# Four in-order queues of a tile pipeline in a new order, its constants made in later turns, and unread matrix products around two stage ends

## The diff under test

The second stage is written as one function for each work, and each engine has a list of (work, lag) that gives its order in a turn, as the first stage has. The arithmetic on the tiles is as before; the waits are on the semaphores of the new works. The constants of the routing are made in turns 1 to 4 and not before the first tile. TensorE gets matmuls of the identity and `wvt` whose result nobody reads (`busy`): 12 in the last two tiles' turns of the first stage, 5 ahead of the second stage and 10 in each of its first three turns, one at each of four places for each of the last three tiles, and 28 behind its last product.

```diff
+def busy(pe, m, bank, n):
+
+    for _ in range(n):
+        pe.matmul(bank[:, 0:CH], m.ident[:, :], m.wvt[:, 0, :], start=True, stop=True)
...
-            in_turn([(w_of, 3), (mixes, 2), (prepare(0), 0), (l1, 4), (l4, 5), (kT_of, 6), (hT_of, 1),
-                     (prepare(1), 0), (l2, 4), (l5, 5), (y_of, 6), (l3, 4), (v_of, 3), (m_of, 1), (kv_of, 6), (l0, 3),
-                     (d_of, 2), (r_and_k, 2), (prepare(2), 0)], TILES)
+            def keep_busy(t):
+                if t >= TILES - 2:
+                    pe.wait_ge(*D("xf2", TILES - 1))
+                    busy(pe, m, xbank[0], 2)
+
+            in_turn([(w_of, 3), (mixes, 2), (prepare(0), 0), (l1, 4), (l4, 5), (kT_of, 6), (keep_busy, 6), (hT_of, 1),
+                     (prepare(1), 0), (l2, 4), (l5, 5), (keep_busy, 6), (y_of, 6), (keep_busy, 6), (l3, 4), (v_of, 3),
+                     (m_of, 1), (kv_of, 6), (l0, 3), (d_of, 2), (r_and_k, 2), (prepare(2), 0)], TILES)
...
+            in_turn([(x2b_of, 5), (rstd1_of, 3), (vh_of, 1), (rh_of, 1), (ve2_of, 6), (rstd2_of, 6), (send, 7),
+                     (xb_of, 0), (x1b_of, 1), (ve0_of, 1), (ve1_of, 2), (rstd0_of, 1), (constants, 0)], TILES)
...
-            def route(t, slot, turn):
-                yield 7
-                dve.wait_ge(*BD("x3", t))
-                norm(RD, 2, x3[slot][:, :], m.mod[1][:, 4, :], t)
-                yield 9
-                dve.wait_ge(*RP("rstd", t))
-                dve.wait_ge(*RD("xm", t))
...
+            def stats2_of(t):
+                dve.wait_ge(*D("x3", t))
+                dve.bn_stats(stats[2][:, :], x3[t % S][:, :]).then_inc(D["st2"], 1)
+
+            def aggr2_of(t):
+                if t:
+                    dve.wait_ge(*PL("ve2", t - 1))
+                dve.wait_ge(*D("st2", t))
+                dve.bn_aggr(mv[2][:, :], stats[2][:, :]).then_inc(D["ag2"], 1)
...
+            def h4_of(t):
+                dve.wait_ge(*PL("rs2", t))
+                dve.wait_ge(*D("xm2", t))
...
-            unrolled_pipeline(in_order(heads, ffn, value, masked, train, route, pick, settle), TILES, S)
...
+            def constants(t):
+                if t == 1:
+                    then(dve.tensor_copy(masks[:, 0, :], m.earlier[:, :]))
+                    then(dve.tensor_copy(masks[:, 1, :], m.later[:, :]))
+                if t == 2:
+                    dve.wait_ge(prepared, 2)
...
+            in_turn([(x1_of, 1), (stats0_of, 1), (aggr0_of, 1), (stats1_of, 2), (aggr1_of, 2), (t3_of, 5), (p_of, 3),
+                     (logits_of, 6), (inverse_of, 3), (x3_of, 5), (pick, 6), (diff_of, 4), (s2_of, 0), (xhat_of, 1),
+                     (xm1_of, 2), (h_of, 2), (stats2_of, 5), (aggr2_of, 5), (yn_of, 0), (settle, 6), (xm2_of, 5),
+                     (h4_of, 5), (t2_of, 1), (x2_of, 1), (t1_of, 0), (constants, 0)], TILES)
...
+            in_turn([(power2_of, 4), (es_of, 5), (h2T_of, 2), (inverse2_of, 4), (power3_of, 4), (ynT_of, 1),
+                     (inverse3_of, 4), (h3T_of, 3), (power4_of, 4), (power5_of, 4), (h4T_of, 6), (w_of, 5),
+                     (inverse4_of, 4), (power1_of, 3), (inverse5_of, 4), (sq_of, 0), (settle, 6),
+                     (inverse1_of, 3)], TILES)
...
-            pe.wait_ge(constants, 15)
-            unrolled_pipeline(in_order(heads, ffn, value, gram, inverse, train, route, settle), TILES, S)
+            def keep_busy(n):
+                def work(t):
+                    if t <= 2:
+                        busy(pe, m, upbank, n)
+                return work
+
+            def keep_busy_late(t):
+                if t >= TILES - 3:
+                    busy(pe, m, hbank, 1)
+
+            busy(pe, m, upbank, 5)
+            in_turn([(settle, 6), (update1_of, 3), (square2_of, 3), (err_of, 4), (square3_of, 3), (h2T_of, 1),
+                     (keep_busy(2), 0), (y_of, 4), (keep_busy_late, 5), (h3T_of, 2), (keep_busy(1), 0),
+                     (update2_of, 3), (f_of, 1), (keep_busy(3), 0), (ynT_of, 0), (keep_busy(1), 0), (square4_of, 3),
+                     (update3_of, 3), (z_of, 0), (keep_busy(3), 0), (h4T_of, 5), (keep_busy_late, 5), (square5_of, 3),
+                     (update4_of, 3), (dw_of, 4), (gram_of, 2), (logits_of, 5), (keep_busy_late, 5), (update5_of, 3),
+                     (square1_of, 2), (xw_of, 3), (keep_busy_late, 5)], TILES)
...
             last.then_inc(CE["gb"], 1)
+            busy(pe, m, upbank, 28)
```

More of the change, by code:

```diff
@@ L1311, in ffn_and_training @@
         ended = sb("c_ended", [P, E, B])
-        prepared, cleared, constants = sem("b_prepared"), sem("b_cleared"), sem("b_constants")
+        prepared, cleared, made = sem("b_prepared"), sem("b_cleared"), sem("b_made")
         x3_out = [sem(f"b_x3_out{s}") for s in range(S)]
[L1315 to L1337, removed]
+        D = Signals(sem, "b_dve", a="s2 yn t1 x1 st0 ag0", b="xhat t2 x2 st1 ag1", c="xm1 h p t0", d="diff t3 x3",
+                    e="st2 ag2 xm2 h4 lgd")
+        PL = Signals(sem, "b_pool", a="xb vh rh", b="x1b ve0 rs0", c="ve1 rs1", d="x2b", e="ve2 rs2")
+        A = Signals(sem, "b_act", a="sq ynTa", b="h2Ta", c="h3Ta pw1 i1 pw2 i2 pw3 i3", d="pw4 pw5 i4 i5 es",
+                    e="w h4Ta")
+        TE = Signals(sem, "b_pe", a="ynT z h2T f", b="h3T g sq1 up1 sq2 sq3", c="up2 sq4 up3 sq5 up4 up5 xw err y",
+                    d="dw h4T", e="lg")
         KD = Steps(sem("pick_dve"), "best0 eq0 rank0 first0 oh0 rest best1 eq1 rank1 first1 oh1 gap den gate0 gate1 "
@@ L1420, in per_turn, with send @@
                 return 2 if last >= TILES - 9 else 1
-            def send(t, slot, turn):
-                yield 8
+            def send(t):
                 if t == batch_of[0][2]:
@@ L1429, in send, with xb_of @@
                         send_tile(u)
-            def heads(t, slot, turn):
-                yield 2
+            def xb_of(t):
                 if t:
[L1434 to L1440, removed]
@@ new lines, in rstd0_of, with ve1_of, rstd1_of @@
+            def rstd0_of(t):
+                if t:
+                    pool.wait_ge(*D("xhat", t - 1))
+                pool.wait_ge(*PL("ve0", t))
+                pool.tensor_tensor(rstd[0][:, :], ve[0][:, :], m.half[:, 0:1], ALU.pow).then_inc(PL["rs0"], 1)
+            def ve1_of(t):
+                pool.wait_ge(*D("ag1", t))
+                pool.tensor_tensor(ve[1][:, :], mv[1][:, 1:2], m.eps[:, :], ALU.add).then_inc(PL["ve1"], 1)
+            def rstd1_of(t):
+                if t:
+                    pool.wait_ge(*D("h", t - 1))
+                pool.wait_ge(*PL("ve1", t))
+                pool.tensor_tensor(rstd[1][:, :], ve[1][:, :], m.half[:, 0:1], ALU.pow).then_inc(PL["rs1"], 1)
@@ new lines, in yn_of, with t1_of @@
+            def yn_of(t):
+                if t:
+                    dve.wait_ge(*TE("ynT", t - 1))
+                dve.wait_ge(*PL("rh", t))
+                dve.scalar_tensor_tensor(heads_of(yn[:, :]), spread(rh[:, :], HEAD), HEAD ** 0.5, heads_of(at(m.y, t)),
+                                         ALU.mult, ALU.mult).then_inc(D["yn"], 1)
+            def t1_of(t):
+                if t:
+                    dve.wait_ge(*D("x1", t - 1))
+                dve.wait_ge(*TE("z", t))
+                dve.tensor_tensor(t1[:, :], hbank[:, CH:2 * CH], m.mod[0][:, 2, :], ALU.mult).then_inc(D["t1"], 1)
@@ new lines, in x1_of, with stats0_of, aggr0_of @@
+            def x1_of(t):
+                dve.wait_ge(*D("t1", t))
+                dve.wait_ge(*PL("xb", t))
+                dve.tensor_tensor(x1[t % S][:, :], t1[:, :], xb[:, :], ALU.add).then_inc(D["x1"], 1)
+            def stats0_of(t):
+                dve.wait_ge(*D("x1", t))
+                dve.bn_stats(stats[0][:, :], x1[t % S][:, :]).then_inc(D["st0"], 1)
+            def aggr0_of(t):
+                if t:
+                    dve.wait_ge(*PL("ve0", t - 1))
+                dve.wait_ge(*D("st0", t))
+                dve.bn_aggr(mv[0][:, :], stats[0][:, :]).then_inc(D["ag0"], 1)
@@ new lines, in stats1_of, with aggr1_of, xm1_of @@
+            def stats1_of(t):
+                dve.wait_ge(*D("x2", t))
+                dve.bn_stats(stats[1][:, :], x2[t % S][:, :]).then_inc(D["st1"], 1)
+            def aggr1_of(t):
+                if t:
+                    dve.wait_ge(*PL("ve1", t - 1))
+                dve.wait_ge(*D("st1", t))
+                dve.bn_aggr(mv[1][:, :], stats[1][:, :]).then_inc(D["ag1"], 1)
+            def xm1_of(t):
+                dve.wait_ge(*D("ag1", t))
+                dve.scalar_tensor_tensor(xm[1][:, :], x2[t % S][:, :], mv[1][:, 0:1], m.mod[1][:, 1, :],
+                                         ALU.subtract, ALU.mult).then_inc(D["xm1"], 1)
@@ new lines, in xhat_of, with t2_of @@
+            def xhat_of(t):
+                if t:
+                    dve.wait_ge(*TE("h2T", t - 1))
+                dve.wait_ge(*PL("rs0", t))
+                dve.tensor_scalar(xhat[:, :], x1[t % S][:, :], mv[0][:, 0:1], rstd[0][:, 0:1], ALU.subtract, ALU.mult)\
```

(187 more changed lines are left out.)

373 lines of the change are left out of this document (126 added, 247 removed).

## The computation

```python
h = _layernorm(x) * (1 + ca) + sa
x = x + ga * _L0_attn_ref(h, ...)        # first stage: the state recurrence of wkv6; its head norm and W_o are in the second
h = _layernorm(x) * (1 + cb) + sb
x = x + gb * _L0_ffn_ref(h, ...)         # second stage: h @ W_f + b
h = _layernorm(x) * (1 + ca) + sa
x = x + ga * _L1_attn_ref(h, ...)        # second stage: scan over time of y = x W.T; W -= eta * scale * (y - v).T x
h = _layernorm(x) * (1 + cb) + sb
x = x + gb * _L1_ffn_ref(h, ...)         # second stage: top-2 of 8 experts and slots; third stage: the experts
...
logits = xt @ Wg + bg
gate_vals, exp_idx = jax.lax.top_k(jax.nn.softmax(logits), 2)
pos = jnp.sum((jnp.cumsum(oh, axis=0) - oh) * oh, axis=-1)
h = gelu(einsum('ecd,edf->ecf', buf, W1) + b1); ye = einsum('ecf,efd->ecd', h, W2) + b2
```

## Baseline

| | |
|---|---|
| median of 3 runs | 1384.7 us (1382.93 to 1385.44) |
| profiled execution | 1386.0 us, span 1384.2 us |
| TensorE (PE) busy | 1204.3 us, 87% |
| VectorE (DVE) busy | 937.6 us, 68% |
| GpSimd (POOL) busy | 739.5 us, 53% |
| ScalarE (ACT) busy | 690.0 us, 50% |
| mean granted TensorE clock | 0.944 of full speed |

### Profiler output for the unedited kernel

How to read it: one execution, slowest core, us unless ns; L and a number is a source line. 1 busy time by engine, 2 the same in 40 slices (tenths; PEclk the granted TensorE clock), 3 DMA queues, 4 the chain that set the end, 5 groups by cost and what they waited for, 6 DMA issues and landing times. The chain is left out here.

```text
span 1384.2 us, 34736 instructions
## 1 busy us (share of the span) xinstructions
PE 1204.3 (87%) x13103; PEld 1095.5 (79%) x13103; DVE 937.6 (68%) x2658; ACT 690.0 (50%) x2096; POOL 739.5 (53%) x1006
## 2 busy tenths in 40 slices
PE   4889999999956888798888885399999999999995
PEld 3678888888735777687777774399999999999995
DVE  4477777777635788778788764456676666767663
ACT  1356776776632555455455442245454454555551
POOL 1355545555424445566566654544756656575652
PEclk9899999999956999999999996599999999999998
DMA  7410000000030010011011010123443433434222
GB/s 182 79 33 4 3 3 3 4 3 3 4 94 2 20 24 22 18 25 24 16 24 24 16 24 20 54 67 77 81 104 77 82 76 81 103 53 106 47 47 23
DMA packets 77620, 60.69 MB, mean 44 GB/s; under 512 B 37355, under 2 KB 71695, under 8 KB 77455
## 3 DMA queue, kind: packets, MB, share of 16 engines
q1 hardware_dynamic: 55118, 36.93, 10.3%
q0 software_dynamic: 19968, 21.14, 9.4%
q10 hardware_dynamic: 2368, 0.40, 0.2%
HBM read 38.44 MB, written 19.99 MB: 42 GB/s over the span
## 5 line engine op out<-in xcount | busy, mean ns | idle before, releaser
L2157 ACT ACTIVATE d_hid<-banks,expert_b 128x246 f32<-128x246 f32 x320 | 131.7, 463 | 205.0 <-PE banks L2188 200.6
L2026 POOL DMA_INDIRECT out<-x_stream,d_who x80 | 130.1, 1627 | 147.9 <-DVE x_stream L2114 122.9
L2086 DVE TENSOR_TENSOR d_hid_lower<-d_hid,d_hid_upper 128x492 fp32r<-128x492 f32 x160 | 102.7, 670 | 127.4 <-ACT d_hid_upper L2149 127.4
L2188 PE MATMUL banks<-d_xg_upper,d_w_upper 128*128 128x246 f32 x640 | 180.9, 283 | 8.7 <-DVE d_xg_lower L2077 5.2
L2206 PE MATMUL banks<-d_w_upper,d_hid_upper 128*123 128x256 f32 x640 | 182.5, 285 | 0.0
L2188 PE MATMUL banks<-d_xg_lower,d_w_upper 128*128 128x246 f32 x640 | 180.5, 282 | 0.0
L2188 PE MATMUL banks<-d_xg_upper,d_w_lower 128*128 128x246 f32 x640 | 180.2, 282 | 0.0
L2206 PE MATMUL banks<-d_w_lower,d_hid_upper 128*123 128x256 f32 x640 | 179.6, 281 | 0.0
L2206 PE MATMUL banks<-d_w_upper,d_hid_lower 128*123 128x256 f32 x640 | 179.6, 281 | 0.0
L609 POOL TENSOR_TENSOR a_xf<-a_xf,a_hT 128x256 f32<-128x256 f32 x128 | 87.8, 708 | 86.8 <-DVE a_xf L688 86.8
L2188 PEld LDWEIGHTS banks<-d_xg_upper,d_w_upper 128*128 128x128 f32 x640 | 123.1, 192 | 10.5 <-issue 6.7
(11 more groups left out here) (293 smaller groups left out, 3287.2 us busy)
## 6 DMA issues: line engine op xcount, KB each, us to landing
expert_w<-in_L_ffn_W SPq DMA_DIRECT2D x16, 1024.0 KB, 5.4
x_stream<-in_L_attn_query SPq DMA_DIRECT2D x64, 64.0 KB, 2.2
out<-b_x SPq DMA_DIRECT2D x64, 64.0 KB, 4.4
normed<-y_stream SPq DMA_DIRECT2D x64, 64.0 KB
y_stream<-in_L_wmod SPq DMA_DIRECT2D x1, 1536.0 KB, 10.0
d_who<-lists,get POOLq DMA_INDIRECT x80, 2.8
x_stream<-normed,d_who POOLq DMA_INDIRECT x80, 2.8
out<-x_stream,d_who POOLq DMA_INDIRECT x80, 3.8
```

The lines of the kernel that those rows point to most:

```text
L2026: pool.indirect_dma_start(out=out[:, :], out_offset=bass.IndirectOffsetOnAxis(ap=token_of(m, n, i), axis=0), in_=res[n % 2][:, i, :], in_o ...
L2086: dve.tensor_tensor(hs[slot % 2][1][:, fs, :], hid[:, fs, :], hs[slot % 2][0][:, fs, :], ALU.subtract).then_inc(HD[f"lower{j}"], 1)
L2157: act.activation(hid[:, f, :], m.bank[1 + j][:, (f % 2) * GROUP:(f % 2 + 1) * GROUP], ACT.Gelu_apprx_tanh, bias=m.b1[s][:, f:f + 1]).then_ ...
L2188: last = pe.matmul(m.bank[1 + f // 2][:, (f % 2) * GROUP:(f % 2 + 1) * GROUP], w1[w][:, k, f * P:(f + 1) * P], xg[slot % 2][x][:, k * GROU ...
```

## Timing with the edit

New time over old: 0.9847, so faster.

The kernel takes 1365.35 us (median, 1358.42 to 1366.28) against 1385.07 us for the kernel before (1382.93 to 1386.97): a ratio of 0.9847, 95% interval 0.9812 to 0.9883 (the two medians alone give 0.9858). The profiled execution took 1366.28 us, its span is 1364.4 us.

The account below looks back on a forecast made before the run. The prediction took waits between in-order engines, with no engine full, to bound the second stage. Its terms 35 + 2 + 3 + 2 = 42 us, less some for drain and longer lags, gave 1346 us, range 1322 to 1374.

Parts of the forecast that it names:

- VectorE would give back 1.1 us of its idle time in each turn, 35 us in all: Second stage: VectorE regains 1.1 of 2.7 idle us a turn, to about 11.7 us; 35 us over some 32 turns.
- the 12.8 us of the prediction: Second stage: length of a turn before the change, from about 23.4 tiles passing in 300 us.
- VectorE's two waits before y_stream and b_p: Second stage, in 300 us: VectorE loses 17.1 us before y_stream on GpSimd's reciprocal root, 10.9 before b_p on TensorE.
- TensorE's 11.0 us of a turn: Second stage: TensorE has at most 11.0 us of work a turn, which overlapping matmuls make too much.
- Constants in later turns, "2 us remain": Second stage's start: moving the constants frees some 6 us, unread products take back most; 2 us remain.
- a sooner clock, "3 us": Unread products may raise the granted clock sooner from 0.50 in 405 to 425 us, worth some 3 us.
- the 6 us: Second stage's start: time freed by moving the constants, behind which b_s came at 409.07, after b_sq at 402.05.
- The 0.5 us a product: Cost of each unread product, about 0.5 us, taken from four matmuls of this size in 2.05 us.
- the experts would begin at full clock, worth 2 us: Second stage's end: 28 products fit TensorE's 16.5 idle us, and the experts could begin at full clock; 2 us.
- The prediction's own way to the slower side: New lists' queues block one another through the inverse's squares and copies: turn 13.2 us, about 1395 us; slower by over 0.2% 0.09.

## Afterwards

### Why the prediction was right in direction and range and forecast twice the gain

**The main cause.** The order of the second stage's queues (the lists by which each engine issues its works in a turn) makes the whole gain: with the new lists alone, without unread products and with the constants made first as before, the kernel took 1363.41 us, a ratio of 0.9835 [0.9814, 0.9857], and the full change takes 1365.35 us. What held a plain turn of the old order (from one tile's y_stream to the next, where no experts are picked) at 11.96 us was a loop through three in-order queues: from TensorE's product z (the heads with wo) over VectorE's list of works to xhat (the normalized rows), TensorE's transpose of xhat and the product err behind it, ScalarE's es (its scaled copy of err) and behind that the copy of the third squares of the inverse, TensorE's fourth squaring, and TensorE's queue from there (the weight update dw, the product y, the product with wf) back to z. One turn of the kernel before shows the way from xhat to the fourth squaring:

```profile
521.43 0.40 DVE L1520 TENSOR_SCALAR b_xhat<-b_x,b_mv,b_rstd 128x256 f32<-128x256 f32 x1
...
521.88 0.44 PE L1811 MATMUL banks<-ident,b_xhat 128*128 128x128 f32 x2 [1.10 <-DVE b_xhat L1520]
522.16 0.60 PE L1889 MATMUL banks<-b_diff,b_inv 128*128 128x256 f32 x2
...
522.79 0.47 ACT L1773 ACTIVATE b_es<-banks,nbeta 128x256 f32<-128x256 f32 x1 [1.70 <-PE banks L1889]
522.81 0.39 PE L1860 MATMUL banks<-b_pw 128*128 128x128 f32 x2
...
523.24 0.38 ACT L1763 ACTIVATE b_pw<-banks 128x256 f32<-128x256 f32 x1
...
523.67 0.49 PE L1858 MATMUL banks<-b_pw 128*128 128x128 f32 x2
```

With the transpose and err moved back in TensorE's old queue the turn stayed at 11.9 us; with es moved back in ScalarE's as well it fell to 11.2 us and the kernel took 1363.88 us. And half of the product y left out, which lies on that loop, took its 0.43 us off the old turn. Moving es alone was not tried; in the rows above the third squares end at 523.20 us and their copy begins at 523.24, so that es holds it back little there. That the new lists gain by opening the same loop was not tried by itself; their trace agrees, since TensorE's 1.1 us before xhat are gone in it. Nor was it tried what took 3 to 4 us off the turns with picking of experts, to which, with the turns behind them, 7.1 of the 17.6 us saved in 26 steady turns belong.

**That VectorE would give back 1.1 us of its idle time in each turn, 35 us in all, was the step that failed.** The mean over 26 steady turns went from 12.67 to 12.00 us, 0.68 us a turn and 17.6 us in all. Two things were wrong in it. First, the 12.8 us of the prediction mixed turns with and without picking; a plain turn took 11.96 us, and the wait that ended last in it was TensorE's on xhat, 1.1 us, not VectorE's two waits before y_stream and b_p, which the prediction named by their totals. With the three works above moved in TensorE's and ScalarE's queues, VectorE's wait before y_stream stayed as long and the turn was 0.7 us shorter all the same; its wait before b_p went with the turn, without a change of its own queue. Second, the new turn has a floor of its own near 11.4 us: TensorE's queue from the product with wf to the transpose of xhat, and then ScalarE's copy of h2T (that transpose, scaled) in four pieces (1.29 us), for which the next product with wf waits. With half of the product z (ynT with wo) left out the new turn fell to 10.94 us; with half of y (h3T with wvt) left out, which runs beside that copy, it stayed at 11.38. The prediction took TensorE's 11.0 us of a turn as overstated and so as no limit.

TensorE's busy share told neither of this. With half of y out it fell from 65.88 to 63.29 us in six plain turns and the turn did not move. The Trainium skill ("Trainium Kernel Development and Optimization", Performance Expectations) calls the busy time of matmuls a bad metric for how close a kernel is to roofline, because matmuls are pipelined. That pair of runs shows another way in which it misleads: the time saved came back as a wait, 0.5 us a turn on the copy of h2T.

**Constants in later turns, "2 us remain", and a sooner clock, "3 us": both came out as nothing.** Without the constants in front the first b_yn (VectorE's normalized heads, which TensorE then transposes) comes 2.3 us after the stage's start and not 8.8 us (kernels without products), but y_stream of tile 1 comes 79.52 us after it, and 79.61 us with the constants in front. What took it back turn by turn was not isolated. The prediction's own terms left less than 2 us: of the 6 us, 11 unread products of 0.5 us take 5.5. In the runs the first transpose came 9.4 us after the stage's start before the change, 5.7 us with the products and later constants, and 2.8 us with later constants alone.

The 0.5 us a product rest on reading a row of 2.05 us as four matmuls. It holds four records of two matmuls, at a granted clock of 0.50 (the 28 products, too, leave 56 records). At that clock, in the first stage's last tiles, two unread products took 1.91 us, so one takes about 1 us. The price came out right where the clock was higher, 4.91 us for 11 at the second stage's start, and that was luck.

The unread products did hold the clock: 0.91 in 405 to 425 us, where it had been 0.50, and the stage's first turns took 77.00 us with them and 79.52 without. But those at the first stage's end, which the prediction left out, stand in the way of its last two tiles, 14.78 us against 11.65 without them. The sum is 0.6 us lost, less than the noise between the runs.

**That the experts would begin at full clock, worth 2 us, failed.** The 28 products fitted into the gap as forecast, 13.68 us, as the granted clock rose in them: 0.50 in 846 to 848 us, 1.00 from 850 to 862. Then TensorE waited 2.98 us, and the experts' first matmuls ran at half clock again:

```profile
858.00:860.00 2.00, 1.90 (x9) 1.33 (x7) 0.00 (x0) 0.00 (x0) 0.00 (x0) 1.00 0.07 29
860.00:862.00 2.00, 0.00 (x0) 0.00 (x0) 0.00 (x0) 0.00 (x0) 0.00 (x0) 1.00 0.00 0
862.00:864.00 2.00, 1.05 (x4) 0.70 (x4) 0.00 (x0) 1.16 (x1) 0.52 (x1) 0.69 0.28 18
864.00:868.00 4.00, 2.39 (x11) 2.42 (x12) 1.34 (x2) 0.13 (x1) 3.09 (x4) 0.50 0.85 255
```

These are windows of the changed kernel: stretch, length, busy us of TensorE, its loads, VectorE, ScalarE and GpSimd, granted clock, DMA. The stretch with the experts took 520.02 us, and 519.88 before.

**What was not foreseen.** The last tiles of the second stage came 8.3 us sooner (48.26 against 56.60 us from tile 27 on), of which 6.2 us with the lists alone. The old order with three works moved has only 1.0 us of it (55.58), so this part belongs to the new lists as a whole; which place in them was not tried. It is also part of why the time lies in the forecast range: without these 8.3 us, which the prediction did not price, it would be some 1373.7 us (an estimate from the stretches measured), at the range's upper end of 1374. So the direction was right for a reason of the kind that was given, waits between in-order queues, but the wait named was not the one, and that the range held was in part luck. And without products the lists' first tiles take 3.3 us longer than the old order's (79.52 against 76.18 us).

**The rivals.** That the products' higher clock made the gain, which the mean granted clock (0.965 against 0.944) suggests, is refuted: without products the clock is 0.948 and the time 1362.97 us. The prediction's own way to the slower side, queues that block one another until a turn takes 13.2 us, did not come about: the mean steady turn took 12.00 us.

### What to carry to other kernels

In a pipeline of in-order queues, follow one turn's loop through all of them before costing an order: an engine's largest total of waits need not be on it, and a work that waits early in one queue (es) can hold back a ready one behind it that another engine needs. Opening the loop took moves in two queues here: two moves in one queue gave nothing, and a third, in another queue and on top of them, gave 22 us. After it, ask what the next loop is: leaving out a matmul in two places of the turn told which stretch set the time.

Unread products did not carry TensorE's clock over a pause here: after 2.98 us of waiting the experts' first matmuls ran at 0.50. Put into a stage's last tiles they cost 3.1 us, and the next stage's first tiles gave back 2.5.

### What the runs showed of the hardware

Operations of VectorE that read two tensors in SBUF took about twice their time when an elementwise operation of GpSimd on 128x256 ran beside them. Before, b_h beside GpSimd's b_xb:

```profile
521.55 0.86 POOL L1435 TENSOR_TENSOR b_xb<-x_stream,wob 128x256 f32<-128x256 f32 x1
521.75 0.94 DVE L1536 SCALAR_TENSOR_TENSOR b_h<-b_xm,b_rstd,mod 128x256 f32<-128x256 f32 x1
```

After, b_h beside the root of four numbers a partition, and x3 beside the addition of bvg:

```profile
513.03 0.77 POOL L1426 TENSOR_TENSOR b_x<-b_x,bvg 128x256 f32<-128x256 f32 x1
513.12 0.95 DVE L1610 TENSOR_TENSOR b_x<-b_t,b_x 128x256 f32<-128x256 f32 x1
...
515.75 1.07 POOL L1418 TENSOR_TENSOR b_rh<-b_vh,minus_half 128x4 f32<-128x4 f32 x1
...
516.08 0.48 DVE L1578 SCALAR_TENSOR_TENSOR b_h<-b_xm,b_rstd,mod 128x256 f32<-128x256 f32 x1
```

The Trainium skill ("GPSIMD Engine Reference", Specifications) says that GpSimd's interfaces to SBUF are shared with VectorE, with contention where a VectorE instruction has two inputs there; the trace agrees, 0.94 against 0.48 us for b_h. The new order took VectorE's work in a plain turn from 9.6 to 8.5 us, mostly this way (57.84 and 50.84 us in six turns). It was not needed for the shorter turn: with three works moved in TensorE's and ScalarE's old queues, VectorE worked 57.33 us in six turns and a turn took 11.2 us. What it is worth in the new order was not tried.
